# Disentangled attention in a vision tower: four batches per loop pass, narrower tables and stacks

### What is the reference?

```python
h = einsum('bhid,oi,od->bho', x, weighted_sum, weight)          # token mixing
q, k, v = split_heads(layernorm(h) @ W + b)                     # (b, 16, 512, 16)
scores = q @ k^T / scale
rel = log_bucket(i - j, 64, 128)                                # constant from |i - j| of about 128 on
re = layernorm(rel_emb)
pos_k = re @ Wpk + bpk; pos_q = re @ Wpq + bpq                  # (16, 128, 16)
c2p = take_along_axis(q @ pos_k^T, clip(rel + 64, 0, 127)) / scale
p2c = swap(take_along_axis(k @ pos_q^T, clip(-rel + 64, 0, 127))) / scale
ctx = softmax(scores + c2p + p2c) @ v
h = h + ctx @ Wo + bo
...                                                             # then 8 experts, 512 tokens each
```

### What was edited?

The hardware loop now takes four batches per pass, with the first four and the last four batches written out. The stack in DRAM is laid out by channel, then slot, with q and k of 512 each; the second variant of k is gone. The constants of far positions go into three more rows of the stack under the near ones, and the blocks beside the diagonal are now spread copies of two values of each row, which GpSimd makes (two copies a head). The write of the tables to the scratch is two transfers of 64 partitions, each with 960 of the 1024 columns. In the projection stage the 24 stack writes of a batch become 12, and the second set of key activations goes.

```diff
@@ -48,12 +48,15 @@
 PITCH = 2 * ROW
 AHEAD = 4
 SLOTS = 6
-SIDE_A = (0, 0, 1, 0, 2, 1)
-SIDE_B = (0, 1, 0, 2, 0, 1)
+SIDE_A = (0, 0, 0, 1, 1, 2)
+SIDE_B = (0, 1, 2, 0, 1, 0)
+RUNS = ((0, 3), (3, 5), (5, 6))
 ST = SLOTS * HD
 PLAIN = 3
-KW = S + S // 2
-SW = S + KW
+TERMS = 6
+ROWS = ST + TERMS + PLAIN
+SW = 2 * S
+EACH = 4
 RING = 8
 LEAD = 5
 NEXT = 3
...
@@ -83,14 +86,19 @@
         eng.sem_inc(passed, 1)
 
 
-def peeled(eng, steps, body):
-
-    body(0, steps == 1)
-    if steps > 2:
-        with eng.Fori(1, steps - 1, 1) as i:
-            body(i, False)
-    if steps > 1:
-        body(steps - 1, True)
+def peeled(eng, steps, body, each=1):
+
+    rounds = steps // each
+    assert rounds * each == steps
+    for e in range(each):
+        body(e, e == steps - 1)
+    if rounds > 2:
+        with eng.Fori(1, rounds - 1, 1) as i:
+            for e in range(each):
+                body(each * i + e, False)
+    if rounds > 1:
+        for at in range(steps - each, steps):
+            body(at, at == steps - 1)
 
 
 def build(nc, io, B):
...
@@ -105,9 +113,9 @@
 
         passed = sem("passed")
         d_tab = dram("d_tab", (2, 3, H, TW), BF16)
-        d_stack = dram("d_stack", (B, NH, ST, SW), BF16)
+        d_stack = dram("d_stack", (B, NH, HD, SLOTS, SW), BF16)
         d_plain = dram("d_plain", (PLAIN, NH, TW), BF16)
-        d_kterm = dram("d_kterm", (B, 3, NH, KW), BF16)
+        d_kterm = dram("d_kterm", (B, TERMS, NH, S), BF16)
         d_v = dram("d_v", (B, S, NH * VROW))
         d_h = dram("d_h", (B, S, H))
         d_skew = dram("d_skew", (RING, P, PITCH))
...
@@ -269,9 +277,8 @@
                 step(nc.vector.tensor_copy(parts[:, :, :, 1], rest[:]))
                 step(nc.vector.tensor_tensor(rest[:], rest[:], parts[:, :, :, 1], ALU.subtract))
                 step(nc.vector.tensor_copy(parts[:, :, :, 2], rest[:]))
-                for side in range(2):
-                    step(nc.vector.tensor_tensor(qk_bias[:, 2 + side], qk_bias[:, 1],
-                                                 consts[:, 0, :, side], ALU.add))
+                step(nc.vector.tensor_tensor(qk_bias[:, 2], qk_bias[:, 1], consts[:, 0, :, 0], ALU.add))
+                step(nc.vector.tensor_tensor(consts[:, 1, :, 1], consts[:, 1, :, 1], consts[:, 1, :, 0], ALU.subtract))
                 for c in range(HC):
                     for side in range(2):
                         ins = nc.vector.tensor_scalar(
...
@@ -327,10 +334,10 @@
     xn = sb("xn", [P, QT, H])
     xnT = sb("xnT", [P, HC, S])
     full_q = sb("full_q", [P, HC, S])
-    full_k = sb("full_k", [P, HC, KW])
-    rest_q, rest_k = sb("rest_q", [P, HC, S]), sb("rest_k", [P, HC, KW])
+    full_k = sb("full_k", [P, HC, S])
+    rest_q, rest_k = sb("rest_q", [P, HC, S]), sb("rest_k", [P, HC, S])
     part_q = sb("part_q", [P, 2, 3, HC, S], BF16)
-    part_k = sb("part_k", [P, 2, 3, HC, KW], BF16)
+    part_k = sb("part_k", [P, 2, 3, HC, S], BF16)
     full_t = sb("full_t", [2 * NH, S])
     part_t = sb("part_t", [2 * NH, 3, S], BF16)
     v_sb = sb("v_sb", [P, QT, NH, VROW])
...
@@ -368,14 +375,15 @@
                     sp.dma_start(d_v[n].rearrange("(t p) o -> p t o", p=P),
                                  v_sb[:].rearrange("p t h r -> p t (h r)")).then_inc(v_out, 16)
                     settled(sp, parts_done, (CH + 1) * (n + 1), passed)
-                    for j in range(SLOTS):
-                        for c in range(HC):
-                            to = d_stack[n, c * NH // HC:(c + 1) * NH // HC, j * HD:(j + 1) * HD]
-                            sp.dma_start(to[:, :, 0:S], part_q[:, u, SIDE_A[j], c]).then_inc(parts_out[u], 16)
-                            sp.dma_start(to[:, :, S:SW], part_k[:, u, SIDE_B[j], c]).then_inc(parts_out[u], 16)
+                    for c in range(HC):
+                        to = d_stack[n, c * NH // HC:(c + 1) * NH // HC].rearrange("h d j x -> (h d) j x")
+                        for j0, j1 in RUNS:
+                            of = part_q[:, u, SIDE_A[j0], c].unsqueeze(1).to_broadcast([P, j1 - j0, S])
+                            sp.dma_start(to[:, j0:j1, 0:S], of).then_inc(parts_out[u], 16)
+                            sp.dma_start(to[:, j0:j1, S:], part_k[:, u, 0:j1 - j0, c]).then_inc(parts_out[u], 16)
                     to = d_kterm[n].rearrange("t h x -> h t x")
-                    sp.dma_start(to[:, :, 0:S], part_t[0:NH]).then_inc(t_out, 16)
-                    sp.dma_start(to[:, :, S:], part_t[NH:, :, 0:KW - S]).then_inc(t_out, 16)
+                    sp.dma_start(to[:, 0:3], part_t[0:NH]).then_inc(t_out, 16)
+                    sp.dma_start(to[:, 3:], part_t[NH:]).then_inc(t_out, 16)
 
             peeled(sp, pairs, body)
             sp.wait_ge(v_out, 16 * B)
...
@@ -488,9 +496,7 @@
                                                bias=qk_bias[:, 0, c:c + 1])
                 else:
                     for out in (full_k[:, c], part_k[:, u, 0, c]):
-                        nc.scalar.activation(out[:, 0:S], src, ACT.Identity, bias=qk_bias[:, 2, c:c + 1])
-                        ins = nc.scalar.activation(out[:, S:], src[:, 0:KW - S], ACT.Identity,
-                                                   bias=qk_bias[:, 3, c:c + 1])
+                        ins = nc.scalar.activation(out, src, ACT.Identity, bias=qk_bias[:, 2, c:c + 1])
                 ins.then_inc(qk_kept, 1)
 
             def keep_terms(n):
...
@@ -641,12 +647,12 @@
     def ps(name, shape, dt=F32):
         return ctx.enter_context(nc.psum_tensor("a_ps_" + name, shape, dt))
 
-    SLOT, ORIGIN, RAW, BACK = 28, 2 + 7, (0, 12), 2 + AHEAD * 28
-    RIGHT, LEFT, OTHER, HOLES = (1, 11, 9), (-7, -1, 5), -5, (-6, 20)
+    SLOT, ORIGIN, RAW, BACK = 28, 7, (0, 13), AHEAD * 28
+    RIGHT, LEFT, OTHER, FAR, HOLE = (1, 11, 9), (-7, -1, 5), 8, -6, 20
     ident = sb("ident", [P, P])
     past = sb("past", [P, 2, P], I32)
-    tabs = sb("tabs", [ST + 3 + PLAIN, 2, NH, TW], BF16)
-    stack = sb("stack", [ST + 3 + PLAIN, SR, SH, SW], BF16)
+    tabs = sb("tabs", [ROWS, 2, NH, TW], BF16)
+    stack = sb("stack", [ROWS, SR, SH, SW], BF16)
     skew_in = sb("skew_in", [P, 2, 2, QT, TW])
     bias = sb("bias", [P, BACK + 2, P])
     high = sb("high", [P, AHEAD, 2, QT - 1])
...
+    PARTS = 6
     TURN = 2
     KEPT = TURN + 2 * GH - 1
     scratch = d_skew.tensor
...
             sp.wait_ge(zeroed_p, 2)
-            sp.dma_start(tabs[ST + 3:, 1], d_plain).then_inc(const_in, 16)
+            sp.dma_start(tabs[ST + TERMS:, 1], d_plain).then_inc(const_in, 16)
 
             def load_stack(b, g):
                 u = g % SR
-                sp.dma_start(stack[0:ST, u], d_stack[b, g * SH:(g + 1) * SH].rearrange("h r x -> r h x")
+                sp.dma_start(stack[0:ST, u], d_stack[b, g * SH:(g + 1) * SH].rearrange("h d j x -> (d j) h x")
                              ).then_inc(stack_in[u], 16)
-                sp.dma_start(stack[ST:ST + 3, u, :, S:], d_kterm[b, :, g * SH:(g + 1) * SH]
+                sp.dma_start(stack[ST:ST + TERMS, u, :, S:], d_kterm[b, :, g * SH:(g + 1) * SH]
                              ).then_inc(stack_in[u], 16)
 
             def load_values(b, half):
@@ -726,13 +732,17 @@
 
                 u, slot = par % 2, par % RING
                 settled(sp, tab_kept, 4 * (n + 1), passed)
-                sp.dma_start(bass.AP(scratch, slot * P * PITCH, [[PITCH + 1, P], [ROW, 2], [1, QT * TW]]),
-                             skew_in[:, u].rearrange("p w t x -> p w (t x)")).then_inc(skew_out[u], 16)
+                half, used = P // 2, QT * TW - P // 2
+                for p0, x0 in ((0, half), (half, 0)):
+                    sp.dma_start(bass.AP(scratch, slot * P * PITCH + p0 * (PITCH + 1) + x0,
+                                         [[PITCH + 1, half], [ROW, 2], [1, used]]),
+                                 skew_in[p0:p0 + half, u].rearrange("p w t x -> p w (t x)")[:, :, x0:x0 + used]
+                                 ).then_inc(skew_out[u], 16)
 
             def read_tables(n, b, hh):
 
                 u, v, slot = hh % 2, hh % AHEAD, hh % RING
-                settled(sp, skew_out[u], 16 * (NH // 2 * b + hh // 2 + 1), passed)
+                settled(sp, skew_out[u], 32 * (NH // 2 * b + hh // 2 + 1), passed)
                 settled(sp, s_kept, QT * (n - AHEAD + 1), passed)
                 raw = bass.AP(flat.tensor, flat.offset + origin(hh) * P,
                               [list(flat.ap[0]), [(RAW[1] - RAW[0]) * P, 2], [1, 7 * P]])
...
@@ -777,18 +787,16 @@
                     if hh % GH == (KEPT + 1) % GH and not early(b, hh, KEPT):
                         store_ctx(b, (hh - KEPT) // GH)
 
-            peeled(sp, B, body)
...
+            peeled(sp, B, body, EACH)
             for g in (NG - 2, NG - 1):
                 store_ctx(B - 1, g)
             sp.wait_ge(ctx_out, 16 * NG * B)
 
         @block.gpsimd
         def _(pool):
-            for at in (0, BACK):
-                nc.gpsimd.memset(bias[:, at:at + 2], 0.0).then_inc(zeroed, 1)
```

(64 more changed lines are left out.)

### What did one profiled run look like?

The page is one execution under the profiler, slowest core; times in us unless marked ns, Lnnn a source line. Parts: engine busy times, 40 slices in busy tenths (PEclk is TensorE's granted clock), DMA queues, the critical chain, the costliest instruction groups (busy, mean ns, idle before and its releaser), DMA issues. The chain is left out here.

```text
span 5484.0 us, 114121 instructions
## 1 busy us (share of the span) xinstructions
PE 4700.0 (86%) x31271; PEld 3327.9 (61%) x31272; DVE 3501.2 (64%) x9058; ACT 2614.8 (48%) x4937; POOL 1568.0 (29%) x3442
## 2 busy tenths in 40 slices
PE   6888888839899999989998998999999997773588
PEld 4666666526666666666666666666666665662555
DVE  3333333348777777777777777777777776775511
ACT  1222223226666666666666666666666663110011
POOL 1222222213323323233332323232322332550022
PEclk8999999969999999999999999999999998885599
DMA  4666666689999999999999999999999995772033
GB/s 138 222 219 218 227 219 219 203 256 363 343 343 356 350 343 347 355 351 339 348 353 341 349 354 349 339 354 345 347 352 351 350 357 198 254 253 92 4 82 78
DMA packets 661617, 1543.63 MB, mean 281 GB/s; under 512 B 39235, under 2 KB 279795, under 8 KB 661107
## 3 DMA queue, kind: packets, MB, share of 16 engines
q1 hardware_dynamic: 654966, 1528.50, 80.3%
q0 software_dynamic: 6144, 8.52, 0.9%
HBM read 762.99 MB, written 773.87 MB: 280 GB/s over the span
## 5 line engine op out<-in xcount | busy, mean ns | idle before, releaser
L998 DVE CUSTOM_DVE_ANT_1 a_scored<-a_ps_m_s,a_bias 128x512 f32<-128x512 f32 x2048 | 1397.1, 682 | 740.2 <-PE a_ps_m_s L866 739.4
L935 ACT ACTIVATE a_probsT<-a_ps_m_t 128x512 f32<-128x512 f32 x2048 | 1230.0, 607 | 1157.3 <-PE a_ps_m_t L875 1156.5
L814 POOL TENSOR_SCALAR_AFFINE_SELECT a_bias<-a_bias 128x128 f32<-128x128 f32 (+2 forms) x2560 | 921.9, 388 | 2364.8 <-DMA a_bias<-d_skew 2283.8
L875 PE MATMUL a_ps_m_t<-a_ident,a_scored 128*128 128x128 f32 x8192 | 1269.0, 278 | 0.5 <-ACT a_probsT L935 0.5
L875 PEld LDWEIGHTS a_ps_m_t<-a_ident,a_scored 128*128 128x128 f32 x8192 | 941.1, 142 | 457.4 <-DVE a_scored L1005 354.7
L929 ACT ACTIVATE a_skew_in<-a_ps_m_tab 128x512 f32<-128x512 f32 x2048 | 1124.9, 615 | 117.4 <-PE a_ps_m_tab L846 63.8
L1005 DVE TENSOR_SCALAR a_scored<-a_scored,a_top_of 128x512 f32<-128x512 f32 x2048 | 1003.2, 510 | 0.0
L866 PE MATMUL a_ps_m_s<-a_ident,a_bias 128*128 128x128 f32 x5120 | 907.3, 275 | 0.0
L861 PE MATMUL a_ps_m_s<-a_stack 99*128 99x512 bf16 (+2 forms) x2048 | 703.0, 343 | 206.0 <-issue 159.7
L846 PE MATMUL a_ps_m_tab<-a_tabs,a_stack 96*128 96x256 bf16 (+1 forms) x4096 | 716.3, 278 | 124.3 <-DMA a_stack<-d_kterm 56.1
L866 PEld LDWEIGHTS a_ps_m_s<-a_ident,a_bias 128*128 128x128 f32 x5120 | 681.7, 142 | 110.3 <-issue 7.5
(11 more groups left out here) (182 smaller groups left out, 3833.0 us busy)
## 6 DMA issues: line engine op xcount, KB each, us to landing
d_skew<-a_skew_in SPq DMA_DIRECT2D x512, 1024.0 KB, 8.4
a_bias<-d_skew SPq DMA_DIRECT2D x512, 896.0 KB, 8.9
a_stack<-d_stack SPq DMA_DIRECT2D x256, 480.0 KB
d_stack<-p_part_k SPq DMA_DIRECT2D x384, 192.0 KB
p_xt<-in_xT SPq DMA_DIRECT2D x32, 2048.0 KB, 9.6
d_stack<-p_part_q SPq DMA_DIRECT2D x384, 128.0 KB
d_ctx<-a_ctx_sb SPq DMA_DIRECT2D x128, 256.0 KB, 8.9
d_v<-p_v_sb SPq DMA_DIRECT2D x32, 544.0 KB, 4.6
```

The costliest lines, as they stand in the source:

```text
L814: nc.gpsimd.affine_select(blocks(r + out[0], (out[1], count)), blocks(r + of, (2, count)), pattern=[[0, count], [-sign, P]], base=0, chann ...
L875: mm = pe.transpose(m_t[:, k % 2, t * P:(t + 1) * P], scored[:, hh % SCORED, t, k * P:(k + 1) * P], ident[:])
L935: nc.scalar.activation(turned_at(hh // GH, hh % GH, k), m_t[:, k % 2], ACT.Exp, scale=SCALE).then_inc(turned, 1)
L998: nc.vector.tensor_tensor_reduce(split(scored[:, hh % SCORED, t]), split(m_s[:, t % 2]), extra, 1.0, -3.0e38, ALU.add, ALU.max, top_of[:, ...
```

### How long did it take before?

| what | before |
|---|---|
| median of 3 runs | 5480.46 us (5474.0 to 5484.76) |
| the profiled execution | 5485.72 us, its span 5484.0 us |
| TensorE busy | 4700.0 us, 86% of the span |
| VectorE busy | 3501.2 us, 64% |
| ScalarE busy | 2614.8 us, 48% |
| GpSimd busy | 1568.0 us, 29% |
| mean DMA rate | 281 GB/s over the span |
| projection, 200 to 1050 us | TensorE busy 746.15 of 850 us, DMA share 0.65 |
| attention, 1300 to 4500 us | DMA share 0.99 to 1.00, 347 to 353 GB/s |
| TensorE idle ahead of the score matmuls of L861 with no releaser in the trace, 1500 to 4500 us | 154.1 us in 28 times, longest 5.8 us |
| GpSimd idle until the table read landed, 1500 to 4500 us | 2022.6 us in 449 times |
| stack load | 480.0 KB for two heads |

### What was expected?

DMA engines and TensorE were taken to bound the attention stage together. From 5480 us, 189 for attention and 20 for projection gave 5271, set at 5280 because smaller packets may not get proportionally cheaper; range 5200 to 5375.

### Faster or slower?

Change in run time: -4.6%.

| kernel | median us | beside the kernel before |
|---|---|---|
| before | 5477.23 (5472.84 to 5484.76, 4 runs) | 1 |
| after | 5229.54 (5219.19 to 5235.46, 4 runs) | 0.9544, 95% interval 0.9531 to 0.9557 |

What follows compares the result with a forecast made beforehand.

Steps and rivals of the forecast that it cites:

- The two terms of the sum: Whole kernel: attention stage 189 us less and projection stage 20 us less, taken from 5480 us to give 5271.
- The projection term: Projection stage: half the stack writes go, keys a third narrower; TensorE busy 746 of 850 us, so about 20 us gained.
- The attention term: Attention stage: a batch falls 5.9 us to 101.5 us, times 32 about 189 us gained.
- the pace of the full DMA engines after the change: Attention stage: DMA engines at 355 GB/s need 6.25 us a head, 100 us a batch, with the change.
- The table write: Attention stage: 64 KB less per write, part of 0.115 of 2.33 MB a head saved with the stack load.
- The loop ends: Attention loop: about 9 us lost once per pass; the change takes away 24 of some 31 loop ends.
- The strongest way to slower: Attention loop: longer body with register arithmetic and split table write delay issue 0.45 us a head, 230 us, giving 5500; chance of slower 0.06.
- GpSimd's two copies: Attention stage, GpSimd: two copies a head add about 0.5 us, in time it waits for the table read.

### Why was the prediction right, and where its sum was wrong?

Measured are 5229.54 us against 5280 forecast, with a range of 5200 to 5375. Direction and range held. The two terms of the sum were wrong in opposite ways, the one 125 us too small and the other 73 too large, so that the total came out near by luck.

The chain from the kernel before to the kernel after, by the ratios of kernels that differ in one step each; every ratio carries about 0.002 to either side, so a step is known to some 15 us:

| step | ratio | worth of 5480 us |
|---|---|---|
| kernel before | 1 | |
| stack in 12 writes | 0.9736 | -145 us |
| narrower keys and stack, far rows, copies on GpSimd | 0.9667 | -38 us (22 by the two profiled spans) |
| four batches per pass | 0.9449 | -119 us |
| table write in two narrow transfers | 0.9544 | +52 us |

**The main cause** is in the projection stage: the 24 stack writes of a batch, issued one after another by the sync engine in 20 of the 32.6 us between two loads of x, held back the next load of x, which stands behind them. With 12 writes alone the kernel before took 5340.84 us, 145 us less, and its projection stage became as short as that of the kernel after (the mixing matmuls end at 940.1 us, after at 941.2, before at 1067.5). The second cause is the longer loop body: taken back to one batch per pass, the kernel after took 5364.49 us, about 124 us more by the ratios.

**The projection term** was forecast at 20 us, from TensorE being busy for 746 of 850 us. This is the step that failed most, the mis-sized term: it is 145 us. A busy share of 88% looked like a stage at its limit, though the 104 us idle in 850 already left room for more than 20. Most of that idle time was one wait (73.7 us for the load of x in 800 us), and the granted clock, 0.96 over 300 to 900 us, was low around these waits (0.79 and 0.87 in the two stretches of ten microseconds at one of them); with the wait gone it was 1.00. From the mixing groups and the windows of 300 to 900 us, a batch fell from 31.9 to 27.8 us. An estimate from the busy shares is that 2.9 us of it were idle time and 1.1 us came from the faster clock. The forecast saw that half of the writes would go, and priced it by TensorE's busy time instead of by the engine that issued them.

**The attention term** was forecast at 189 us and is 116 by the traces (3398.4 to 3282.6 us). The forecast that DMA engines and TensorE bound this stage together is borne out, and so is that the longer body alone would give less than its stops: alone, in the kernel before, it brought 45 us, but 119 to 124 on top of the narrower stack. The bytes behave alike. With one batch per pass the narrower stack brought 15 us of the stage; with four it brought 108 (3355.6 to 3247.6, the kernel before with four batches against the kernel after with one wide table write). Either step alone gives 15 or 43 us of the stage, both together 151.

What the forecast had wrong in this term is the pace of the full DMA engines after the change. It took 6.25 us a head, from 355 GB/s; measured are 6.47, which is 2.22 MB at 343 GB/s. A batch so took 103.5 us instead of 101.5, and 32 times that difference is 64 of the 73 us.

**The table write** is where that pace was lost, and so the second step that failed. The forecast took 64 KB off each write as a saving, by bytes over rate, and put the second transfer of each write at nothing. With the write as one transfer of all 1024 columns the kernel after took 5183.35 us, 46 us less; with two transfers of full width, 5301.12 us. So two transfers cost 118 us and the narrower columns return 72 (115 and 62 by the ratios). The rate of the DMA engines was taken as a constant (355 GB/s); it was 358 with one transfer and 343 to 345 with two, at the same full share. The forecast named the second transfer only in its case for slower, as time to issue.

**The loop ends** were counted right: 19 stops of about 5.5 us in 2000 us before, 4 after. Their price of 9 us each was high. The one table write in 16 that a loop end held up came 13.3 to 14.4 us after the write ahead of it (kernel before, 2000 to 2900 us), where most others stand about 6.15 us apart, so 7 to 8 us more. And with the one wide table write, 24 fewer loop ends shortened the attention stage by 136 us (3383.4 to 3247.6), 5.7 us each, as the DMA engines were full then. The Trainium skill, "Runtime: NRT & Kernel Launch", section "Instruction fetch mechanics", says that prefetch is sequential and that a taken branch out of the current window makes the engine wait for a DMA fetch of its target. The traces agree in what they show: TensorE sat 5.5 us, with nothing in the trace that it waited for, once per pass, and the stops became fewer as the passes did. That it was a fetch that it waited for, no run here shows.

**The strongest way to slower**, that the longer body with more register arithmetic, and the table write as two transfers, hold up the issue of work by 0.45 us a head, did not come about: the longer body brought 124 us. The two transfers did cost 0.23 us a head, half of that price, but for another reason than the forecast gave. By the packet records the packets of one DMA engine took 6.67 us a head with two transfers of full width instead of 6.43 with one, while the sync engine, which issues them, still waited 629 of 2000 us in the kernel after.

**GpSimd's two copies** were put at 0.5 us a head, into time in which it waits. Its busy time rose by 0.8 us a head (600.23 us for 298 heads before, 861.67 for 309 after), and it still waited for the table read in 1077.2 of 2000 us.

### What carries over to other kernels?

A stage with a moderate DMA share and one engine at 88% may still be held by the instruction stream that issues the transfers. Take the load that the engine waits for, look at what stands ahead of it in the issuing engine's program, and add up those issue times; here they were 20 of 32.6 us, although the issuing engine also waited. Where two limits lie close together, as here, lower both before you judge either: each step measured alone looked small (15 and 43 us of a stage that both together shortened by 151). Before bytes are trimmed by cutting one transfer in two, ask what the second transfer does to DMA engines that are already full, and not only what its issue costs.

### What was not expected of the hardware?

- One more transfer a head of the same total bytes cost 0.23 us a head of fully busy DMA engines (118 us / 512), with 16 more packets under 512 bytes. The Trainium skill, "DMA: Bandwidth & Descriptors", section "Why a DMA increments its semaphore by 16 and not by 1", says that each participating engine ends its part with a strongly ordered write of +1, which lands only after that engine's data. The count of 16 agrees. These packets themselves took about 11 ns each, 0.01 us a head; the rest lies in slower packets of other transfers, those of the unchanged table read above all (171 ns instead of 161). Whether the ordered writes or the cut into 64 partitions slows them, no run here tells apart.
- The issue of an unchanged stack load took a median of 1.43 us with split table writes and 0.41 us with whole ones. A sync engine that looks busy issuing may be held back by what it issued before; the traces show the longer issue, not its cause.
- The time to issue a stack write did not go by its size. With twelve writes a batch, those of three slots took 0.37 to 0.39 us, those of two slots 0.49 to 1.11 us and those of one slot 0.83 to 0.87 us (499.33 to 509.99 in that timeline); in the kernel before, one slot took a median of 0.62 us. What sets it stays open.
- Around a stop of 5.5 us TensorE worked at a lower granted clock: in the ten microseconds from 2030 us of the kernel before it was busy for 4.61 us at 0.66. At full clock that would be about 3.0 us (an estimate, 4.61 times 0.66), so stop and clock together make about 7 us.
